# Half of a stem moved in among attention outputs, with its input prepared earlier

**Trace summary.** How to read it: one execution, slowest core, us unless ns; L and a number is a source line. 1 busy time by engine, 2 the same in 40 slices (tenths; PEclk the granted TensorE clock), 3 DMA queues, 4 the chain that set the end, 5 groups by cost and what they waited for, 6 DMA issues and landing times.

```text
span 485.7 us, 7761 instructions
## 1 busy us (share of the span) xinstructions
PE 412.6 (85%) x2630; PEld 290.0 (60%) x2630; DVE 295.8 (61%) x1128; ACT 227.6 (47%) x548; POOL 156.2 (32%) x168
## 2 busy tenths in 40 slices
PE   3894367499979979999897997999897988989997
PEld 2473244356755567656665874557674855767575
DVE  2562456744458479954599877463599886367213
ACT  2473256433545675336446534436546532642520
POOL 3114677301557333006565610015466400000000
PEclk9995568959995599999999997599999999999999
DMA  6649765599744322087354410095353400000000
GB/s 129 156 111 250 203 177 153 145 289 244 200 124 140 98 65 67 2 215 207 101 147 133 121 47 2 16 240 172 108 149 100 115 0 2 0 1 1 18 2 18
DMA packets 60022, 54.27 MB, mean 112 GB/s; under 512 B 44242, under 2 KB 52335, under 8 KB 59983
## 3 DMA queue, kind: packets, MB, share of 16 engines
q1 hardware_dynamic: 50336, 25.42, 20.8%
q0 software_dynamic: 9216, 28.32, 20.4%
q10 hardware_dynamic: 431, 0.03, 0.1%
HBM read 38.70 MB, written 15.06 MB: 111 GB/s over the span
## 4 chain that ended last, share of the span: by engine, by line
PE 64%; DVE 11%; ACT 9%; POOL 6%; issue 6%; DMA 3%; ACTq 1%; DVEq 0%; POOLq 0%
PE bank L910 9%; PE bank L882 7%; POOL ring L530 6%; PE bank L604 5%; PE bank L889 4%; PE bank L585 4%; PE bank L679 4%; PE bank L615 4%; PE bank L801 3%; PE bank L820 3%; PE bank L805 2%; PE bank L761 2%; PE bank L563 2%; DMA ring<-cells,cell 2%; DVE o L1462 2%
## 5 line engine op out<-in xcount | busy, mean ns | idle before, releaser
L530 POOL DMA_INDIRECT ring<-cells,cell x144 | 143.8, 998 | 202.7 <-DVE cell L1347 67.9
L1369 DVE SCALAR_TENSOR_TENSOR bank<-ring,corner,bank 128x96 f32<-128x96 f32 x224 | 52.9, 312 | 18.4 <-ACT bank L1085 18.3
L1209 ACT ACTIVATE hid<-bank,b_up 128x288 f32<-128x288 f32 x72 | 32.0, 497 | 61.6 <-PE bank L889 61.5
L679 PE MATMUL bank<-w_dcn,shared 128*128 128x192 f32 x192 | 42.3, 360 | 15.4 <-ACT shared L1094 15.4
L910 PE MATMUL bank<-w_down,hid 128*128 128x192 f32 x288 | 52.1, 332 | 0.0
L882 PE MATMUL bank<-xfT,w_up 128*128 128x288 f32 x144 | 44.5, 433 | 5.5 <-ACT hid L1209 5.3
L910 PEld LDWEIGHTS bank<-w_down,hid 128*128 128x128 f32 x288 | 46.2, 190 | 4.6 <-issue 4.4
L679 PEld LDWEIGHTS bank<-w_dcn,shared 128*128 128x128 f32 x192 | 33.2, 202 | 24.0 <-ACT shared L1094 20.1
L1085 ACT ACTIVATE bank<-ring,corner 128x96 f32<-128x96 f32 x112 | 31.5, 335 | 13.3 <-DMA ring<-cells,cell 13.3
L585 PE MATMUL bank<-xt,w_stem 48*96 48x384 f32 x96 | 33.3, 801 | 1.2 <-DVE h L1386 1.2
L882 PEld LDWEIGHTS bank<-xfT,w_up 128*128 128x128 f32 x144 | 25.0, 193 | 14.4 <-ACT hid L1209 7.8
(11 more groups left out here) (186 smaller groups left out, 678.8 us busy)
## 6 DMA issues: line engine op xcount, KB each, us to landing
cells<-ring SPq DMA_DIRECT2D x16, 864.0 KB, 9.6
xs<-in_x_dram SPq DMA_DIRECT2D x28, 108.0 KB
ring<-cells,cell POOLq DMA_INDIRECT x144, 3.1
w_down<-in_L_ffn_W_dram SPq DMA_DIRECT2D x3, 576.0 KB, 7.1
hid<-in_L_tok_dcn_w_dram SPq DMA_DIRECT2D x1, 1152.0 KB, 7.8
w_up<-in_L_ffn_W_dram SPq DMA_DIRECT2D x3, 384.0 KB, 4.3
out_dram<-y SPq DMA_DIRECT2D x8, 96.0 KB, 2.1
w_up_rest<-in_L_ffn_W_dram SPq DMA_DIRECT2D x6, 96.0 KB, 4.0
```

The lines of the kernel that those rows point to most:

```text
L530: pool.indirect_dma_start(ring[:, ring_slot(k), j, :], None, table[0:HALF_CELLS, :] if k < EARLY else table, bass.IndirectOffsetOnAxis(ap= ...
L679: mm = pe.matmul(tokens_out(t), samp[:, n % 2, i, :], w_dcn[:, CHUNKS * (k % QUADS) + i, :], start=(k % QUADS == 0 and i == 0), stop=(k % ...
L1209: act.activation(hid[:, e % 2, f, :], up_bank(g, n)[:, 0:TOK], ACT.Gelu, bias=b_up[:, n:n + 1]).then_inc(gelu_done, 1)
L1369: ins = dve.scalar_tensor_tensor(acc[:, k % 3, :, j, :] if c == 3 else part_sum, ring[:, ring_slot(k), j, C1 * c:C1 * (c + 1)].rearrange(" ...
```

**Old kernel.**

| what | value |
|---|---|
| median of three runs | 484.86 us |
| the profiled execution, its own time | 487.57 us |
| span of its trace | 485.7 us |
| TensorE busy | 412.6 us, 85% of the span |
| VectorE busy | 295.8 us, 61% |
| ScalarE busy | 227.6 us, 47% |
| GpSimd busy | 156.2 us, 32% |
| the chain that ended last: TensorE / VectorE / ScalarE / GpSimd | 64% / 11% / 9% / 6% |

**Computes.**

```
h = leaky(batchnorm(conv4x4_stride4(x)))        # the stem: 96 channels on a 24 x 24 grid
offset = conv4x4_stride4(h)                     # 32 values for each of 36 tokens
h = leaky(batchnorm(deform_conv(h, offset)))    # bilinear samples of h at 16 taps, 192 channels
h = h + layernorm(h + attention(layernorm(h)))  # linear attention, 12 heads of 16, 64 features
h = h + experts(layernorm(h))                   # 3 experts of 768, the best gate alone counts
```

**Modification.** In the first group's attention, the three transposes of the first half of the third group's stem stand behind every second product of `attend`. Its six products stand in pairs: before the last tile of `channels`, behind it, and behind the projection. The second half follows there as before. ScalarE's copies and scalings are placed to match: two scalings stand ahead of the copies of the attention's turned outputs, four behind them, and `combine_start` now stands between the halves. The products go round other PSUM banks, with the waits that this asks for. GpSimd rearranges the first half's images ahead of the wait for the third batch of fetches (k = 2) and the second half's ahead of the fetches of the fourth (k = 3); before, it did so at k = 3 and k = 5.

```diff
--- before.py
+++ after.py
@@ -268,6 +268,7 @@
         pool_turns, dve_turns = sem("pool_turns"), sem("dve_turns")
 
         IN_SBUF = 2
+        SECOND_BANKS = (7, 4, 5, 6, 7, 5, 7, 4, 3, 2, 7, 4)
         RSQRT = 7
         MOMENTS = 7 + RSQRT
 
@@ -316,7 +317,7 @@
 
         def stem_bank(g, n):
 
-            banks = ((2, 3, 4, 7), (4, 7), (7, 4, 3, 2), (0, 1, 2, 3))[g]
+            banks = ((2, 3, 4, 7), (4, 7), SECOND_BANKS, (0, 1, 2, 3))[g]
             return ps[banks[n % len(banks)]]
 
         def row_bank(g, u):
@@ -512,10 +513,10 @@
                 pool.wait_ge(idx_ready, 2 * g + 1)
                 pool.wait_ge(h_stored[0], 32 * (g + 1))
                 for k in range(BATCHES):
+                    if g == 1 and k == 2:
+                        rearrange_rows(2, 0)
                     pause(g, k)
                     if g == 1 and k == EARLY:
-                        rearrange_rows(2, 0)
-                    if g == 1 and k == EARLY + 2:
                         rearrange_rows(2, 1)
                     if k == EARLY:
                         pool.wait_ge(h_stored[1], 32 * (g + 1))
@@ -557,6 +558,8 @@
                 pe.wait_ge(x_ready, 2 * g + s + 1)
                 for j in range(first, last):
                     u = 3 * s + j
+                    if g == 2 and u in (3, 4):
+                        pe.wait_ge(bn_evac, bn_done(g, (4, 6)[u - 3]))
                     if u >= 2:
                         pe.wait_ge(xt_evac, 6 * g + (u - 1))
                     for i in range(4):
@@ -573,12 +576,18 @@
                         pe.wait_ge(bn_odd, (n - 3) // 2)
                     elif g == 1 and n >= 2:
                         pe.wait_ge(bn_evac, bn_done(g, n - 1))
+                    elif g == 2:
+                        before = [m for m in range(n) if SECOND_BANKS[m] == SECOND_BANKS[n]]
+                        if before:
+                            pe.wait_ge(bn_evac, bn_done(g, before[-1] + 1))
+                        if n == 7:
+                            pe.wait_ge(ln2_chain, 3)
+                        if n in (2, 3):
+                            pe.wait_ge(xt_evac, 6 * g + 3)
                     elif n >= 4:
                         pe.wait_ge(bn_evac, bn_done(g, n - 3))
                     elif g == 1 and n == 0:
                         pe.wait_ge(idx_ready, 2)
-                    elif g == 2 and n == 1:
-                        pe.wait_ge(ln2_chain, 3)
                     elif g == 3 and n == 2:
                         pe.wait_ge(z_evac, 3 * g)
                     at = 64 * (i % 2)
@@ -738,9 +747,11 @@
                     down(g - 1, 1, 2)
                     down(g - 1, 1, 1)
 
-            def channels(g, src, ready, s, tiles):
+            def channels(g, src, ready, s, tiles, early_stem=False):
 
                 for t, (t0, n) in enumerate(tiles):
+                    if early_stem and t == 2:
+                        stem_products(2, 0, 0, 2)
                     pe.wait_ge(ready, 3 * g + t + 1)
                     for m, (first, last) in enumerate(((0, WIDE), (WIDE, C2))):
                         mm = pe.transpose(ps[m][0:last - first, t0:t0 + n], src[0:n, t, first:last], ident[0:n, 0:n])
@@ -836,10 +847,14 @@
                         mm = pe.matmul(ps[2 + b][0:n, 102 * i:102 * i + 34 * ni], qp[:, p, t0:t0 + n],
                                        kv[:, t, p, 0:ni, :], start=True, stop=True)
                     mm.then_inc(out_mm, 1)
+                    if g == 0 and b == 1:
+                        stem_x(2, 0, t, t + 1)
 
             def project(g):
                 pe.wait_ge(t3_evac, 3 * g + 1)
                 for tiles in ((0, 1), (2,)):
+                    if g == 0 and tiles == (2,):
+                        pe.wait_ge(bn_evac, bn_done(2, 2))
                     for t in tiles:
                         t0, n = ROWTILES[t]
                         pe.matmul(ps[2 + t][0:n, 0:C2], lnT[:, 0, t0:t0 + n], w_proj[:, 0, :], start=True, stop=False)
@@ -983,14 +998,16 @@
                 attend(g)
                 if has_last:
                     up_wide(g - 1, 2, 0)
-                channels(g, xa, xa_ready, t3_mm, TILES)
+                channels(g, xa, xa_ready, t3_mm, TILES, early_stem=(g == 0))
+                if g == 0:
+                    stem_products(2, 0, 2, 4)
                 if has_last:
                     up_rest(g - 1, 2, 0)
                 project(g)
                 if g == 0:
-                    for s in range(2):
-                        stem_x(2, s)
-                        stem_products(2, s)
+                    stem_products(2, 0, 4, 6)
+                    stem_x(2, 1)
+                    stem_products(2, 1)
                 if has_last:
                     up(g - 1, 2, 1)
                     down(g - 1, 1, 0)
@@ -1027,19 +1044,19 @@
 
         @block.scalar
         def _(act):
-            def stem_xt(g, s=1):
+            def stem_xt(g, s=1, first=0, last=3):
 
                 act.wait_ge(stem_mm, 12 * g + 6 * s)
-                for j in range(3):
+                for j in range(first, last):
                     act.wait_ge(xt_mm, 6 * g + 3 * s + j + 1)
                     act.activation(xt[:, 4 * j:4 * j + 4, :], ps[5 + (3 * s + j) % 2][0:STEM_ROWS, 0:4 * ROWS],
                                    ACT.Copy).then_inc(xt_evac, 1)
 
-            def stem_bn(g, s):
+            def stem_bn(g, s, begin=0, end=6):
 
                 if later(g):
                     act.wait_ge(off_mm, 2 * (g - 1) + (s + 1))
-                for i in range(0, 6, 2 if g == 0 else 1):
+                for i in range(begin, end, 2 if g == 0 else 1):
                     n = 6 * s + i
                     act.wait_ge(stem_mm, 12 * g + n + 1)
                     first = 8 * (i // 2) + i % 2
@@ -1198,6 +1215,8 @@
                     src = ps[2 + b][0:n, 0:306].rearrange("t (p i c) -> t p i c", p=3, i=3)
                     act.activation(o[0:n, t, 3 * b:3 * b + 3, :], src[:, :, 0, :], ACT.Copy,
                                    scale=own[0:n, 0:1]).then_inc(o_first, 1)
+                    if g == 0 and b == 1:
+                        stem_xt(2, 0, t, t + 1)
 
             def gelus(g, e, start=0, count=FCH):
 
@@ -1262,15 +1281,18 @@
                 exps(g)
                 kv_high(g)
                 outputs_first(g)
+                if g == 0:
+                    stem_bn(2, 0, 0, 2)
                 copy_banks(g, t3_mm, lnT, t3_evac)
+                if g == 0:
+                    stem_bn(2, 0, 2, 6)
                 if has_last:
                     gelus(g - 1, 2)
                 if has_next:
                     combine_start(g + 1)
                 if g == 0:
-                    for s in range(2):
-                        stem_xt(2, s)
-                        stem_bn(2, s)
+                    stem_xt(2, 1)
+                    stem_bn(2, 1)
                 copy_banks(g, t4_mm, xfT, t4_evac)
 
             steps(step)
```

**Predicted.** It took this stretch to be bound by TensorE's order of work, not the layer norm: 4.3 us to be had, minus 0.6 for added scalings, gives 3.7 us, nothing counted for the clock; predicted 481.0 us, range 476.5 to 485.0.

**After the run.** New time over old: 0.9896, so faster.

| | median us | lowest to highest, runs |
|---|---|---|
| kernel before | 485.56 | 482.40 to 488.70, 20 |
| with the change | 481.44 | 477.10 to 486.03, 20 |

The ratio is 0.9896, 95% interval 0.9872 to 0.9920: 1.0% faster. By the medians that is 4.1 us. All ratios here compare fast runs alone (those within 1.5% of the fastest of the same kernel) while the medians are of all runs, so that the two can differ by up to 0.7%.

The account below looks back on a forecast made before the run.

Parts of the forecast that it names:

- its sum: Stretch up to the turning of the normalised tokens: 4.3 us to be had minus 0.6 for added scalings, 3.7 us.
- That TensorE's order and not the layer norm bounds the stretch: Normalised tokens ready at 156.41 us, TensorE reaches their transposes at 160.70 behind the stem; 4.3 us to be had.
- That nearly all would reach the end: Behind the stretch: later steps wait on one another, so nearly all of the 3.7 us should reach the kernel's end.
- That TensorE waits for the second rearrangement of images: Within the third group's stem: TensorE waits for images at 152.30 to 153.68 us; the change takes this wait away.
- That the extra scalings delay the layer norm by 0.4 to 0.9 us: Two added ScalarE scalings ahead of the attention outputs' copies, 0.62 us each, first mostly in idle time; projection also later.
- the term of -0.6: The sum's deduction for two added ScalarE scalings that make projection and layer norm come 0.4 to 0.9 us later.
- the ceiling: Most to be gained before the layer norm sets the end of this stretch: 4.3 us.
- That the rest of the stem would end level with the layer norm, even at half clock: Stem left behind the projection should end at about 156 to 157 us even at half clock.
- That nothing should be counted for the clock: Clock may hold with filler among the attention outputs; counted as nothing, range widened downwards by up to 4 us.
- That the clock might fall late and cost something: Falls at about 155 us, low into second group's sampling, `combine_start` delaying second half's copies: about 486.5 us; slower 0.15.

**Why the prediction was right, and where its sum was not.**

The prediction was 481.0 us and the measured median 481.44, with 74% on faster; the forecast drop was 3.9 us (from 484.86, the median of three runs), the measured one 4.1 (from 485.56, the median of twenty). **The main cause**: before, TensorE had the whole stem of the third group to do between the first group's projection and the turning of the normalised tokens, though these were ready 4.2 us earlier. The change does half of that stem in TensorE's idle time among the attention outputs. That pays in two ways: less work stands ahead of the turning, and the fuller outputs keep TensorE at 2.4 GHz through the projection. From the first output product to the turning (the stretch) it took 20.85 us in place of 25.11, and what follows came 4.26 us earlier. An estimate from the rows of the two kernels puts about 1.9 us of this down to the clock and 2.4 to the order. The time came out as forecast, and in part by luck: the prediction left out one gain and one loss that nearly cancel.

- *That TensorE's order and not the layer norm bounds the stretch* was right. The tokens were ready 4.2 us before TensorE came to turn them; with the change 0.65 us before. With ScalarE's corners (its first scalings of the fetched samples) moved behind the stem as well, TensorE did wait for the layer norm, and the stretch took 19.5 us.
- *That nearly all would reach the end* was right as far as it can be read. From ScalarE's corners of the third batch to the second group's outputs it took 64.6 to 64.7 us in both kernels; the 250.2 to 254.3 us behind that vary by as much as the effect.
- *That TensorE waits for the second rearrangement of images*, and that the change takes this wait away, was a misreading of the chain. TensorE was at the first half's products until 153.67 us, and the images were ready at 153.68. With the images early and nothing else changed, this place took 0.12 us less. No term of the sum hung on it.
- *That the extra scalings delay the layer norm by 0.4 to 0.9 us* was right for the projection's start (0.73 us later within the stretch), but not for the layer norm's end, which came 0.7 us earlier (20.20 for 20.89 us). The projection ran at full clock and took 2.3 us in place of 3.5; another 0.3 us was gained on VectorE, for a reason not looked into. So the term of -0.6 had the wrong sign, and the ceiling was higher.
- *That the rest of the stem would end level with the layer norm, even at half clock* was right only with the help of the clock. It ended 0.65 us late, since TensorE waited 0.84 us for two of ScalarE's scalings and 1.96 us for a copy behind the corners of `combine_start`, which stand between the halves. The sum had not priced these 2.8 us. By the estimate above it would have ended another 1.9 us later at half clock, and the order alone would have given 2.4 us and not 3.7.
- *That nothing should be counted for the clock* is the step that was mis-sized. The projection took 2.32 us at full clock and 3.48 at half, which is 1.2 us. The two products behind it took 0.82 us against 2 x 0.77, which is another 0.7 us on the chain (an estimate, since no run has the change's order at half clock). The eight transposes behind them ended while TensorE waited for ScalarE and shortened nothing.
- *That the clock might fall late and cost something* was half right: it fell late, 13.8 us into the stretch and not at 8.5, and cost nothing, since it stood at 0.50 there before as well.

The runs tell the two causes apart only in part. With the old order and early images, spare copies of the moved work, of no use in themselves, gave 1.05%, as much as the change; the early images alone took 485.64 us, beside 486.38 for the kernel before, a ratio of 0.9989 (0.9951 to 1.0027). With nothing among the outputs and three quarters of the first half's TensorE work left out, the stretch shortened to the same 21.9 us although the clock fell at 9.3, and the kernel by 0.5%. So either cause alone brings the stretch from 25.1 to 21.9 us once the images are early; the real change has both and reaches 20.85, and 19.8 in another execution. It needs all its parts: with the products put back behind the projection it took 484.90 us, and with the second half's images late 484.15, against 479.90 (486.4 before).

The Trainium skill ("TensorE: Matmul & The Clock Gate", section "HAM oscillation — how this bites in real kernels") advises, for a matmul kernel that waits for DMA between short bursts, to restructure the loop so that TensorE stays warm. What was tried here is near to it, spare work in the gaps and no other loop, and it had the effect: with all gaps filled the clock stayed at 1.00, and the 8.0 us behind the turning became 4.9. The Trainium skill, on the same page ("What's actually happening"), says that activity releases the throttle. These traces don't bear that out in so plain a form: before the change TensorE was busy 2.00 of 2 us in nearly every window from 144 to 166 us, all at 0.50 to 0.51.

**What to carry to other kernels.**

Before work is moved into idle time of TensorE, look at the granted clock behind that idle time: the filling can be worth as much as the moving, as the spare copies showed, which gave the whole 1% with no work of TensorE moved once the images were early (and 2.1 us by the medians, not clear of noise, with the images late). Then look for the wait that moves in: here ScalarE's `combine_start` between the halves, and once it stood last, the layer norm. Move all parts of such a step together: the late second rearrangement cost TensorE about 0.1 us in the old order, and 6.29 us of idle time behind the moved work. And when the chain of waits names a late input, look at what the waiting engine was busy with until then.

**What the runs showed of the hardware that was not expected.**

The clock stayed low for long while TensorE was busy. In the kernel before it stood at half for 24 us, from 144 to 167.9 us, with TensorE busy for 2.00 of 2 us in all windows but one (1.95); in the changed one for 17 us, and for 10 us in another execution of it. Windows of TensorE in the kernel before, at the end of that time:

```profile
166.00:168.00 2.00, 2.00 (x11) 0.52 0.06 21
168.00:170.00 2.00, 2.00 (x12) 1.00 0.00 0
```

The point at which it falls moves from execution to execution of the same kernel: 13.8 and 16.7 us into the stretch in two profiles of the change. TensorE's program ahead of the stretch is the same in all kernels, and yet the first output product starts anywhere from 129.6 to 135.5 us in the fourteen profiles; in the earliest (129.6 us) the clock was at 1.00 in all windows from 90 us up to the stretch, in the kernel before it was at half from 96 to 110 us. The clock goes with the time of whole executions too: of the twenty of the changed kernel, the four under 480 us had a mean granted clock of 0.925 to 0.932, and the five over 484 us one of 0.908 to 0.915. That is a likely reason why single runs spread by 6 to 9 us around an effect of 4; what sets the clock's course in an execution is open.

That the filling among the outputs delays the fall was seen in every profile with both the transposes and the products there (13.8 to 21.9 us, or not at all, against 7.0 to 9.4 without). The transposes alone did not delay it there (7.0 us, one profile), while 22 transposes in the wait for the layer norm, behind a stem at full clock, kept it at 1.00 in two profiles. What in the filling does it was not tried.
